# Node stage of a graph and expert layer: exponential in two parts between the rectified parts, logits one iteration later, a bias moved to VectorE

## The edit

- ScalarE: the exponential of group n, one instruction before, becomes two (4 and 3 tiles), issued after the fourth and the sixth of the eight rectified parts of group g. The seven normalising instructions stand one behind each of the first seven rectified parts, and belong to the group before (g - 1). ScalarE copies the logits from PSUM (`taken`), where VectorE did it with the addition of the bias.
- TensorE: `forward` is split in `hidden` and `back`. The logits of group g - 1 stand between them, one iteration later than before. The seven matmuls that put the second layer's bias in PSUM (one row by one row) are gone.
- VectorE: `biased` adds that bias to h, all 7 tiles in one instruction, ahead of `local`. `choose` works two groups back. `scaled` stands behind `attended`, as before, but for the first group.
- SyncE: x of group g is loaded once group g - 1 is normalised, one iteration later than before. GpSimd: the first deviation of an iteration stands ahead of the gather of rows.

```diff
@@ sync
+                if g >= 1:
+                    sp.wait_ge(xm_r, GRP * g)
+                    sp.wait_ge(x1_w, 16 * g)
+                    sp.dma_start(x[:, :, :], rows(A["x"])[:, group(g), :]).then_inc(x_l, 16)
+                    sp.dma_start(rows(A["xm_d"])[:, group(g - 1), :], fo[:, :, :]).then_inc(xm_w, 16)
                 if g >= 0:
                     sp.wait_ge(x1_r, g + 1)
                     sp.dma_start(rows(A["x1_d"])[:, group(g), :], x[:, :, :]).then_inc(x1_w, 16)
-                    sp.wait_ge(xm_r, GRP * (g + 1))
...
@@ gpsimd
+                if 0 < n < NG:
+                    pool.wait_ge(sta, n + 1)
+                    deviation(rsa, mva).then_inc(rsa_r, 1)
                 if n + 1 < NG:
                     gather_rows(n + 1)
-                if n < NG:
-                    pool.wait_ge(sta, n + 1)
-                    deviation(rsa, mva).then_inc(rsa_r, 1)
@@ tensor
-            def forward(g):
+            def hidden(g):
...
+
+            def back(g):
                 pe.wait_ge(fT_r, 8 * (g + 1))
...
                 for k in tiles:
-                    out = hp[:, k // 2, (k % 2) * D:(k % 2 + 1) * D]
-                    pe.matmul(out, K.ones[0:1, :], W.vec[0:1, 5, :], start=True, stop=False)
+                    if g and k == GRP - 1:
+                        pe.wait_ge(lgt_r, g)
                     for m in range(4):
-                        mm = pe.matmul(out, fT[:, m, k * P:(k + 1) * P], W.w2[:, m, :], start=False, stop=(m == 3))
+                        mm = pe.matmul(hp[:, k // 2, (k % 2) * D:(k % 2 + 1) * D], fT[:, m, k * P:(k + 1) * P], W.w2[:, m, :], start=(m == 0), stop=(m == 3))
...
                 if g >= 0:
-                    forward(g)
+                    hidden(g)
+                if g >= 1:
+                    logits(g - 1)
+                if g >= 0:
+                    back(g)
                 if n < NG:
                     gate(n)
-                if g >= 0:
-                    logits(g)
+            logits(NG - 1)
@@ scalar
+            def grown(n, s):
+                k = slice(SETS[s][0], SETS[s][-1] + 1)
+                act.activation(tmp[:, k, :], hl[:, k, :], ACT.Exp, bias=minus[:, 0:1]).then_inc(el_r, 1)
+
+            def taken(g):
+                act.wait_ge(lg_r, g + 1)
...
+                act.activation(lg[:, :, :], logit.rearrange("p (t e) -> p t e", e=EX), ACT.Copy).then_inc(lgt_r, 1)
...
-                    rectified(g, 0)
-                    rectified(g, 1)
-                if g >= 0:
-                    rectified(g, 2)
-                    rectified(g, 3)
+                    for i in range(8):
+                        rectified(i // 2, i % 2)
+                        if n < NG and i == 3:
+                            act.wait_ge(mn_r, n + 1)
+                            grown(n, 0)
+                        if n < NG and i == 5:
+                            grown(n, 1)
+                        if g >= 1 and i < GRP:
+                            normalised(g - 1, i)
                     act.wait_ge(gp_f, banks[0])
                     act.sem_inc(fT_r, 8)
...
+                if g >= 1:
+                    pairs(fq_r)
+                    taken(g - 1)
                 if n < NG:
-                    act.wait_ge(mn_r, n + 1)
-                    act.activation(tmp[:, :, :], hl[:, :, :], ACT.Exp, bias=minus[:, 0:1]).then_inc(el_r, 1)
                     gate(n)
-                if g >= 0:
-                    act.wait_ge(rsx_r, g + 1)
...
@@ vector
-                dve.wait_ge(el_r, n + 1)
+                dve.wait_ge(el_r, 2 * n + 2)
...
+            def biased(g):
+
+                dve.wait_ge(hq_r, GRP * (g + 1))
+                ch.step(dve.tensor_tensor(h[:, :, :], h[:, :, :], row(5), ALU.add))
...
                     residual(n)
+                    if n == 0:
+                        scaled(n)
                     attended(n)
-                    scaled(n)
-                if g >= 1:
-                    take_logits(g - 1)
-                    choose(g - 1)
+                    if n:
+                        scaled(n)
+                if g >= 0:
+                    biased(g)
+                if g >= 2:
+                    choose(g - 2)
                 if n < NG:
                     local(n)
...
-            take_logits(NG - 1)
+            choose(NG - 2)
             choose(NG - 1)
```

More of the change, by code:

```diff
@@ L1654, in combine_nodes @@
         fT_r, hp_r, hp_f, stb, rsb_r, stx, rsx_r, fq_r, lg_r, lgt_r = ph.sems("fT_r hp_r hp_f stb rsb_r stx rsx_r fq_r lg_r lgt_r")
+        cho_r = ph.sem("cho_r")
         dch, ach, pch = ph.sems("dch ach pch")
@@ L1681, in _ @@
                     sp.dma_start(rows(A["x1_d"])[:, group(g), :], x[:, :, :]).then_inc(x1_w, 16)
-                    sp.wait_ge(xm_r, GRP * (g + 1))
-                    sp.dma_start(rows(A["xm_d"])[:, group(g), :], fo[:, :, :]).then_inc(xm_w, 16)
-                    if n < NG:
-                        sp.wait_ge(x1_w, 16 * (g + 1))
-                        sp.dma_start(x[:, :, :], rows(A["x"])[:, group(n), :]).then_inc(x_l, 16)
+            sp.wait_ge(xm_r, GRP * NG)
+            sp.dma_start(rows(A["xm_d"])[:, group(NG - 1), :], fo[:, :, :]).then_inc(xm_w, 16)
             sp.wait_ge(x1_w, 16 * NG)
@@ L1721, in _ @@
             gather_rows(0)
+            pool.wait_ge(sta, 1)
+            deviation(rsa, mva).then_inc(rsa_r, 1)
             pool.wait_ge(tw, 16)
@@ L1807, in forward @@
                     pe.wait_ge(hp_f, g)
-                    pe.wait_ge(lgt_r, g)
                 else:
@@ L1823, in logits @@
                 pe.wait_ge(fq_r, GRP * (g + 1))
+                pe.wait_ge(hp_f, g + 1)
                 for k in tiles:
@@ L1866, in pairs, with rectified, normalised @@
                     act.sem_inc(done, 1)
[L1868 to L1871, removed]
+            def rectified(m, s):
+                b = summed()
+                act.activation(fT[:, m, s * HT:(s + 1) * HT], gp[:, b, 0:HT], ACT.Relu, bias=W.f1b[:, m:m + 1]).then_inc(gp_f, 1)
+            def normalised(g, k):
+                if k == 0:
+                    act.wait_ge(rsx_r, g + 1)
+                    if g:
+                        act.wait_ge(xm_w, 16 * g)
+                act.activation(fo[:, k, :], x[:, k, :], ACT.Identity, scale=rsx[:, k:k + 1], bias=shx[:, k:k + 1]).then_inc(xm_r, 1)
+            def grown(n, s):
[3 more added lines that the diff above has]
+                act.wait_ge(lg_r, g + 1)
+                if g:
+                    act.wait_ge(cho_r, g)
+                act.activation(lg[:, :, :], logit.rearrange("p (t e) -> p t e", e=EX), ACT.Copy).then_inc(lgt_r, 1)
             def leave(k):
@@ L1892, in _ @@
                 if g >= 0:
-                    if g:
-                        act.wait_ge(lg_r, g)
                     pairs(hq_r)
@@ L1897, in _ @@
                         act.wait_ge(hp_r, 4 * g)
-                    rectified(g, 0)
-                    rectified(g, 1)
-                if g >= 0:
-                    rectified(g, 2)
-                    rectified(g, 3)
+                    for i in range(8):
[7 more added lines that the diff above has]
+                            normalised(g - 1, i)
                     act.wait_ge(gp_f, banks[0])
                     act.sem_inc(fT_r, 8)
+                else:
+                    act.wait_ge(mn_r, n + 1)
+                    grown(n, 0)
+                    grown(n, 1)
+                if g >= 1:
+                    pairs(fq_r)
+                    taken(g - 1)
                 if n < NG:
-                    act.wait_ge(mn_r, n + 1)
-                    act.activation(tmp[:, :, :], hl[:, :, :], ACT.Exp, bias=minus[:, 0:1]).then_inc(el_r, 1)
                     gate(n)
-                if g >= 0:
-                    act.wait_ge(rsx_r, g + 1)
[L1911 to L1915, removed]
+            for k in tiles:
+                normalised(NG - 1, k)
+            pairs(fq_r)
+            taken(NG - 1)
         @block.vector
@@ L2055, in second @@
                 stats(x, mvx, stx)
[L2057 to L2061, removed]
+            def biased(g):
+                dve.wait_ge(hq_r, GRP * (g + 1))
+                ch.step(dve.tensor_tensor(h[:, :, :], h[:, :, :], row(5), ALU.add))
             def choose(g):
+                dve.wait_ge(lgt_r, g + 1)
+                ch.step(dve.tensor_tensor(lg[:, :, :], lg[:, :, :], W.gb[:, :].unsqueeze(1).to_broadcast([P, GRP, EX]), ALU.add))
                 for k in tiles:
@@ L2074, in choose @@
                                           i2[:, :, :].unsqueeze(3).to_broadcast([P, GRP, 2, EX]), ALU.is_equal))
+                dve.sem_inc(cho_r, 1)
             for n in range(NG + 1):
```

## The program it belongs to

```python
h_local = elu((agg + x).reshape(n, 256) + gat_b)
h_local = layer_norm(h_local, ln_local_g, ln_local_b)
h_attn = layer_norm(x + y[inv], ln_global_g, ln_global_b)
gate = sigmoid(h_local @ wl.T + h_attn @ wg.T)
h = gate * h_local + (1.0 - gate) * h_attn
ff = relu(h @ ff1_w.T + ff1_b) @ ff2_w.T + ff2_b
x1 = x0 + layer_norm(h + ff, ln2_g, ln2_b)      # x0: the input of the kernel
xm = layer_norm(x1)                              # input of the experts
gate_logits = xm @ gate_w + gate_b               # the two largest of 16 choose the experts
```

## Baseline

| what | value |
|---|---|
| time, median of 3 (lowest to highest) | 3578.99 us (3576.32 to 3579.05) |
| the profiled execution, its span | 3577.21 us, 3575.3 us |
| busy over the span: PE, DVE, ACT, POOL | 2497.0, 2262.3, 1463.0, 1786.8 us |
| first and last read of `com_h` for the turns of h | 2194.8 us, 2628.5 us from the span's start |

### Profiler output for the unedited kernel

One profiled execution on the slowest core, in us unless ns is written; L12 is line 12 of the kernel. 1 busy time (PEld: TensorE's weight loads), 2 busy tenths in 40 slices (PEclk: granted clock), 3 DMA queues, 4 the chain that ended last, 5 costly groups with the idle time before them and its releaser, 6 DMA issues. The chain is left out here.

```text
span 3575.3 us, 38038 instructions
## 1 busy us (share of the span) xinstructions
PE 2497.0 (70%) x10202; PEld 1619.6 (45%) x10202; DVE 2262.3 (63%) x3274; ACT 1463.0 (41%) x3338; POOL 1786.8 (50%) x1607
## 2 busy tenths in 40 slices
PE   7846247727888888888888846888861099999632
PEld 6722213314444444444444424655641088888411
DVE  6656438859999999999999946776742000000366
ACT  2279136536555566555555522333320022222100
POOL 3574432237777777777777734453214611111464
PEclk8757568859999999999999977878875599999755
DMA  9221323356666666666666651232114366666443
GB/s 350 70 74 17 137 95 133 131 173 189 191 194 192 188 193 189 192 195 194 189 192 195 193 131 56 77 103 63 42 42 144 110 213 211 209 206 208 147 156 113
DMA packets 427009, 544.91 MB, mean 152 GB/s; under 512 B 142590, under 2 KB 367625, under 8 KB 416137
## 3 DMA queue, kind: packets, MB, share of 16 engines
q0 software_dynamic: 67152, 221.92, 21.0%
q1 hardware_dynamic: 213146, 173.73, 16.1%
q10 hardware_dynamic: 146576, 147.87, 12.8%
HBM read 311.81 MB, written 231.58 MB: 152 GB/s over the span
## 5 line engine op out<-in xcount | busy, mean ns | idle before, releaser
L1229 POOL DMA_INDIRECT run_pay<-table,run_ids x798 | 944.7, 1184 | 257.4 <-issue 223.6
L1307 PE MATMUL run_ep<-run_pay,run_mask 128*128 128x260 f32 x1568 | 450.5, 406 | 53.8 <-ACTq L1414 53.7
L1564 DVE TENSOR_TENSOR_SCAN run_hh<-run_da,run_dbx 128x898 f32<-128x898 f32 x224 | 452.8, 2021 | 0.0
L1297 PE MATMUL run_ys<-run_hc,k_ident 128*128 128x448 f32 x896 | 422.1, 601 | 1.8 <-DVE run_hc L1521 1.8
L1413 ACT ACTIVATE run_ob<-run_ep 128x260 f32<-128x260 f32 x784 | 300.8, 384 | 280.7 <-PE run_ep L1307 241.0
L2326 DVE COPY exp_xT<-exp_tr 128x512 f32<-128x512 f32 x64 | 44.2, 691 | 565.8 <-PE exp_tr L2258 562.2
L1307 PEld LDWEIGHTS run_ep<-run_pay,run_mask 128*128 128x128 f32 x1568 | 284.3, 195 | 224.5 <-issue 143.4
L1389 ACT ACTIVATE run_da<-run_dt,run_a_neg 128x448 f32 (+1 forms) x450 | 273.1, 654 | 0.0
L1513 DVE TENSOR_TENSOR run_pay<-run_pay,run_wp 128x1792 f32<-128x1792 f32 x112 | 225.7, 2015 | 54.2 <-ACT run_pay L1395 54.2
L1521 DVE TENSOR_TENSOR run_hc<-run_hh,run_cc 128x896 f32<-128x896 f32 x224 | 242.6, 1083 | 17.3 <-PE run_cc L1270 3.7
L2298 ACT ACTIVATE exp_hT<-exp_hp,exp_w 128x256 f32<-128x256 f32 x256 | 100.3, 474 | 370.0 <-PE exp_hp L2268 370.0
(11 more groups left out here) (371 smaller groups left out, 4628.8 us busy)
## 6 DMA issues: line engine op xcount, KB each, us to landing
agg_d<-run_ob ACTq DMA_DIRECT2D x112, 910.0 KB
disp_d<-prj_zero SPq DMA_DIRECT2D x16, 1024.0 KB
exp_xt<-disp_d SPq DMA_DIRECT2D x64, 256.0 KB, 7.7
eout_d<-exp_yo ACTq DMA_DIRECT2D x64, 256.0 KB, 2.2
dtu_d<-min_dtu SPq DMA_DIRECT2D x15, 896.0 KB, 3.6
run_pay<-table,run_ids POOLq DMA_INDIRECT x798
szq_d<-min_szq SPq DMA_DIRECT2D x14, 896.0 KB, 4.6
run_szq<-szq_d SPq DMA_DIRECT2D x14, 896.0 KB, 5.8
```

The costliest lines, as they stand in the source:

```text
L1229: pool.indirect_dma_start(pay[:, g % RING, k, :], None, A["table"], bass.IndirectOffsetOnAxis(ids[:, g % GPC, k:k + 1], 0)).then_inc(gat[g ...
L1297: mm = pe.matmul(ys[:, h, 0:TC], K.ident[:, :], hc[:, n % KEPT, h, :], start=(n == 0), stop=(n == NS - 1))
L1307: pe.matmul(ep[:, k % EB, 0:ROW], mask[:, g % 2, k, :], pay[:, g % RING, k, :], start=True, stop=True).then_inc(ep_r, 1)
L1564: ch.mark(dve.tensor_tensor_scan(hh[:, q, :, :].rearrange("p a t -> p (a t)"), da[:, q, :, :].rearrange("p a t -> p (a t)"), dbx[:, q, :, ...
```

## Measured

Run time went down by 1.6%.

The changed kernel takes 3521.37 us (median of 4; 3520.46 to 3523.21) against 3579.02 us before: a ratio of 0.9839 with a 95% interval of 0.9822 to 0.9856, 57.6 us less. The profiled execution took 3521.15 us, its span is 3518.9 us.

What follows compares the result with a forecast made beforehand. The prediction took ScalarE's order, with no engine full, to close the node stage's loop of about 72 us; iterations of 65 to 66 us, six times, save 36 to 42 us in all: 3540 us, range 3512 to 3564 us.

Steps and rivals of the forecast that it cites:

- the length of an iteration: Node stage loop: an iteration of about 72 us comes to 65 to 66 us, 6 to 7 us less.
- the first chain: Node stage, ScalarE's order: exponential behind rectified parts, first layer and logits; VectorE idles 14.31 us, 74.2 us over six iterations.
- one term of the second: TensorE's second layer in the new order: without its bias, seven times 1.99 us instead of 2.55 us.
- The sum: Node stage iteration: second layer ends some 45 us after the mix, VectorE needs 19 to 20 us more: 65 to 66 us.
- the first group saves the logits' slot: Start of the node stage loop: the first group has no logits' slot to spend; no size given.
- 45 forecast: TensorE in an iteration: the second layer ends some 45 us after the mix.
- some 6 forecast: VectorE in an iteration: it waits some 6 us for the second layer.
- 19 to 20 forecast: VectorE behind the second layer: it needs 19 to 20 us more to the next mix's end.
- seven times 1.99 us: TensorE's second layer: seven tiles without bias at 1.99 us each, instead of 2.55 us.
- the exponential would not come free: First layer: the exponential's input is ready some 15 us after the mix; ScalarE waits there, TensorE too, two PSUM banks ahead.
- the last group pays the logits' slot back: End of the node stage loop: the last group pays back the logits' slot the first saved; no size given.
- The strongest rival: First-layer stall drops TensorE's clock, second layer at half speed: 14 us more, 7 us slower six times, 3621 us; slower 0.05.

## Afterwards

### Why the prediction was right

The forecast was 3540 us, 39 us less than before; the kernel took 3521.4 us, 57.6 us less. Direction and the length of an iteration were right; one source of gain was missed, and it was not seen that the parts are worth little by themselves.

**The main cause.** In the order of before VectorE waited for the exponential (74.2 us in six iterations), because the exponential stood behind the rectified parts, the first layer and the logits of the group before. An iteration took 71.7 us. Moving the logits behind the first layer ends that wait, but then another chain closes the loop: from one mix of h TensorE works through the first layer, the logits and the second layer, and VectorE, which waits for the second layer, needs 19.6 us more to the end of the next mix. With the bias matmuls still in the second layer this chain is as long as the first. With the logits moved alone (and what goes with them) the kernel got only 7.2 us faster (3569.14 us), at 71.8 us an iteration; the second layer ends 51.5 us behind the mix. With the bias matmuls taken from TensorE alone it got 4.8 us faster (3572.69 us), at 71.5 us an iteration: TensorE is done earlier and waits 9.85 us for the normalised rows in an iteration where it waited 5.27 us. With both it got 50.8 us faster (3526.69 us), at 64.0 us; the second layer ends 45 us behind the mix. The prediction read the first chain from VectorE's wait and counted the bias as one term of the second. It did not say that either part without the other would give next to nothing.

What makes the second chain so long with the logits moved alone is not the bias by itself. Its second layer takes 22.7 us, and 14.0 us with both parts. By the tiles at full clock the bias is some 5.7 us of this difference of 8.7 us. The rest, some 3 us by estimate, is TensorE's clock: the first two tiles ran at a granted clock of 0.50 and took 4.86 us each instead of 2.55 us. No run tells the two apart.

**The iteration.** The sum gave 65 to 66 us, six times. Five of the six intervals between the groups' turns of h are 66.0 us in the mean. The first is 55.8 us, since no logits stand in it; that the first group saves the logits' slot was forecast too. In an iteration of the middle of the loop the second layer ends 46 us behind the mix (45 forecast), VectorE waits 7 us for it in all (some 6 forecast), and needs 19.6 us more to the next mix's end (19 to 20 forecast). Within this sum two errors cancel, which is luck. The second layer was put at seven times 1.99 us, 13.9 us, and takes 14.1 us. But a tile without its bias takes 1.73 us and not 1.99 us, so the bias is worth 0.82 us a tile and 5.8 us an iteration instead of the 3.9 us forecast; and the first 3.6 us of the layer run at half the clock, which gives back 1.8 us of that.

**The exponential.** It was forecast that the exponential would not come free: ScalarE waits for its input and TensorE with it. That is what the trace shows: 3.65 us on ScalarE and 4.82 us on TensorE amid the first layer. The split is a loss. With the exponential whole behind all eight parts and all else kept the kernel took 3509.83 us, ratio 0.9819 (0.9803 to 0.9836) against 0.9839 (0.9822 to 0.9856) with the split; these intervals overlap. With the first iteration in the order of before, the kernel took 3526.69 us without the split and 3537.55 us with it, and there the intervals lie apart, though barely (0.9839 to 0.9872, and 0.9876 to 0.9909). By the traces the stage is 10.7 and 10.6 us shorter without the split.

**What was missed.** The prediction took its gain from the loop alone. The change also lets GpSimd compute the first group's deviation as soon as its input is there, and VectorE use it at once. Before, VectorE waited 12.5 us for it. With that order put back the kernel took 3537.55 us, 16 us more, and the stage 13.7 us more. The wait stood in the profile before, as VectorE's longest single wait for GpSimd in the stage; the diff moved just that instruction. The stage's 53.7 us can be counted in two ways. By place: 13.5 us ahead of the first group's turns of h (95.8 us before, 82.3 after), 43.6 us between the first group's and the last's, less 3.4 us behind these. So the loop with its end gave 40.2 us, close to the forecast's 39 us, and the rest is the first iteration, for which the prediction had no term; the time is in the range because the range was wide enough for it. By part: 50.6 us for logits and bias together, 13.7 us for the first iteration, less 10.7 us for the split. The stage began 3 us earlier after (2096.24 against 2099.24), but in the eight traces, none of which changes a thing ahead of it, it begins anywhere from 2093.9 to 2100.8 us.

**The last group.** That the last group pays the logits' slot back is borne out: from its first turn of h to the first instruction of the next phase it takes 73.8 us (2564.5 to 2638.35) where it took 70.4 us (2624.6 to 2695.00). The 3.4 us are net: in this stretch too the second layer runs without its bias.

**The way to the other side.** The strongest rival, by which the kernel would have become slower, was that the stall amid the first layer drops TensorE's clock and the second layer runs at half speed, 14 us more an iteration. Windows of the changed kernel (busy us of PE, PEld, DVE, ACT, POOL, then granted clock, DMA share, GB/s):

```profile
2320.60:2324.00 3.40, 3.37 (x5) 1.73 (x6) 3.22 (x5) 2.30 (x4) 2.87 (x2) 0.50 0.41 125
2326.00:2332.00 6.00, 4.21 (x29) 2.93 (x28) 5.63 (x18) 3.32 (x8) 0.00 (x0) 1.00 0.86 254
2332.00:2335.00 3.00, 3.00 (x16) 3.00 (x16) 2.92 (x8) 0.00 (x0) 2.67 (x3) 0.50 0.31 108
2335.00:2338.60 3.60, 3.60 (x10) 2.88 (x11) 3.31 (x8) 0.26 (x1) 2.85 (x3) 0.50 0.27 74
2338.60:2349.00 10.40, 10.40 (x49) 9.17 (x48) 3.67 (x4) 0.00 (x0) 2.27 (x1) 0.99 0.09 26
```

Behind the stall the clock is at 0.50, which is 1.2 GHz, but for the end of the first layer; then it is back at 1.00, 2.4 GHz. It falls once more amid the logits. So the first 3.6 us of the second layer run at 0.50 and the other 10.4 us at 0.99: about 2 us lost instead of 14. Nor does this stretch need the stall. With the exponential whole the first layer runs through, and the second layer still begins with 3.6 us at 0.50:

```profile
2331.70:2335.30 3.60, 3.60 (x10) 2.88 (x11) 3.42 (x9) 0.26 (x1) 2.82 (x3) 0.50 0.13 37
```

The rival came nearest where the logits were moved alone: there the second layer ran at 0.50 for its first 9.7 us.

### What to carry to other kernels

A long wait of one engine shows one chain of a loop; before it is taken for the gain, follow the loop along the chain that would be next, through all its engines, and ask whether it is as long. Here two moves that gave 0.2% each gave 1.4% together, so a part that measures as nothing in the old kernel may be needed for nearly all of the gain in the new one. Read an iteration's length from several of them: with the logits moved alone they take 71.1 and 72.3 us by turns. And read the first and last turns of a short loop by themselves: of seven groups, the first one's wait of 12.5 us alone was nearly a quarter of the result.

### What the runs showed of the hardware

A bias put into PSUM as a matmul of one row is not small work. Its groups in the kernel with the bias by TensorE again (duration in ns: least, median, largest):

```profile
L1823 PEld LDWEIGHTS com_hp<-cmw_w,com_fT x392: 186/190/337, 2203.2 to 2642.5; 128*128 128x128 f32 x196
L1823 PE MATMUL com_hp<-cmw_w,com_fT x392: 379/379/796, 2203.2 to 2642.7; 128*128 128x256 f32 x196
...
L1821 PEld LDWEIGHTS com_hp<-cmw_vec,k_ones x98: 181/184/333, 2202.5 to 2640.6; 1*128 1x128 f32 x98
L1821 PE MATMUL com_hp<-cmw_vec,k_ones x98: 374/478/791, 2202.5 to 2640.8; 1*128 1x256 f32 x98
```

The weight load of one row lasts 184 ns and that of 128 rows 190 ns; the matmul of one row is shown with 478 ns and that of 128 rows with 379 ns (ends of matmuls are modelled; by the starts in this kernel's second layer, 2348.22, 2348.85 and 2350.77 us, the two of one row take 0.63 us, the eight full ones 1.92 us; eight full ones take 1.73 us where no one-row matmul stands between them). The weight loads stand idle for 0.33 us at each change from the one kind to the other:

```profile
2348.85 1.59 PEld L1823 LDWEIGHTS com_hp<-cmw_w,com_fT 128*128 128x128 f32 x8 [0.33 <-issue]
2350.77 0.29 PEld L1821 LDWEIGHTS com_hp<-cmw_vec,k_ones 1*128 1x128 f32 x2 [0.33 <-issue]
```

By the Trainium skill, TensorE: Matmul & The Clock Gate, section "LDWEIGHTS (loading the stationary operand)", a weight load's time goes by its columns and not by its rows; the trace agrees. By the Trainium skill, the same page, section "Why this matters for your kernels", a single matmul of 32 rows takes as long as one of 128; no run here has one of 32 rows, and those of one row took rather longer, in a stream where they alternate with full ones.

In the first iteration before, GpSimd stood for 7.28 us between its last issue of a gather and the first deviation, with no releaser in the trace. In the four other kernels with that order it stood there for 7.05 to 7.90 us. What it did there stays open.
